# Maxima split on GpSimd and copied out by ScalarE, reciprocals of the groups on GpSimd

**Trace summary.** How to read it: one execution, slowest core, us unless ns; L and a number is a source line. 1 busy time by engine, 2 the same in 40 slices (tenths; PEclk the granted TensorE clock), 3 DMA queues, 4 the chain that set the end, 5 groups by cost and what they waited for, 6 DMA issues and landing times.

```text
span 697.2 us, 14678 instructions
## 1 busy us (share of the span) xinstructions
PE 639.1 (92%) x5428; PEld 318.7 (46%) x5428; DVE 600.3 (86%) x1261; ACT 376.0 (54%) x725; POOL 152.7 (22%) x218
## 2 busy tenths in 40 slices
PE   2999885985999999999999999999999998857997
PEld 2974342543344444444444444444444434753443
DVE  6468889898998999999999999999999936457887
ACT  1510000454037888888888888888888884220000
POOL 4161001465002222211221222222212212200000
PEclk9999998998559999999999999999999999657999
DMA  9000000145210111110111111111101042200112
GB/s 293 20 1 0 0 1 0 46 156 182 70 40 11 55 40 27 51 56 31 30 57 47 29 42 56 39 29 50 55 32 29 12 108 86 70 1 0 30 31 60
DMA packets 34083, 34.39 MB, mean 49 GB/s; under 512 B 9952, under 2 KB 24544, under 8 KB 34016
## 3 DMA queue, kind: packets, MB, share of 16 engines
q1 hardware_dynamic: 34016, 33.50, 16.0%
HBM read 22.11 MB, written 10.75 MB: 47 GB/s over the span
## 4 chain that ended last, share of the span: by engine, by line
PE 76%; DVE 13%; issue 4%; DMA 3%; ACT 1%; POOL 1%; SPq 1%; DVEq 0%; POOLq 0%; ACTq 0%
PE bank L1130 22%; PE bank L1112 17%; PE bank L1028 14%; PE bank L1099 10%; DVE pmax L898 5%; PE bank L985 3%; PE bank L1095 2%; PE bank L977 2%; PE bank L1038 1%; DVE stats L721 1%; DVE prob L847 1%; PE bank L1141 1%; DMA parts_dram<-parts 1%; PE bank L1015 1%; PE bank L1088 1%
## 5 line engine op out<-in xcount | busy, mean ns | idle before, releaser
L692 ACT ACTIVATE prob<-bank 128x512 f32<-128x512 f32 x576 | 312.8, 604 | 94.8 <-PE bank L1112 86.8
L898 DVE TENSOR_REDUCE pmax<-bank 128x1 f32<-128x512 f32 (+2 forms) x576 | 351.6, 676 | 9.9 <-PE bank L1099 9.8
L1099 PE MATMUL bank<-stack_k,stack_q 48*128 48x128 bf16 (+2 forms) x1280 | 205.7, 275 | 2.6 <-DVE pmax L898 2.4
L1112 PE MATMUL bank<-stack_q,stack_k 50*128 50x512 bf16 (+3 forms) x768 | 189.2, 333 | 0.1
L1130 PE MATMUL bank<-prob,v_st 128*32 128x256 f32 (+2 forms) x2304 | 185.4, 394 | 0.5 <-POOL prob L601 0.5
L601 POOL TENSOR_SCALAR_AFFINE_SELECT prob<-prob 128x512 f32<-128x512 f32 x128 | 80.2, 644 | 330.9 <-ACT prob L692 330.9
L1028 PE MATMUL bank<-xnt_all,ews 128*128 128x512 f32 x256 | 117.4, 616 | 8.0 <-DVE acc_odd L811 4.5
L1112 PEld LDWEIGHTS bank<-stack_q,stack_k 50*128 50x128 bf16 x768 | 54.1, 94 | 134.1 <-ACT prob L692 114.0
L1099 PEld LDWEIGHTS bank<-stack_k,stack_q 48*128 48x128 bf16 x1280 | 92.3, 97 | 32.9 <-DVE pmax L898 19.7
L1028 PEld LDWEIGHTS bank<-xnt_all,ews 128*128 128x128 f32 x256 | 49.6, 198 | 69.9 <-issue 56.8
L1130 PEld LDWEIGHTS bank<-prob,v_st 128*32 128x32 f32 x2304 | 45.7, 108 | 56.3 <-issue 42.0
(11 more groups left out here) (92 smaller groups left out, 399.3 us busy)
## 6 DMA issues: line engine op xcount, KB each, us to landing
parts_dram<-parts SPq DMA_DIRECT2D x16, 384.0 KB, 3.5
stack_q<-parts_dram SPq DMA_DIRECT2D x32, 96.0 KB
stack_k<-parts_dram SPq DMA_DIRECT2D x32, 96.0 KB
x_sb<-x SPq DMA_DIRECT2D x4, 512.0 KB, 6.1
stack_q<-parts_dram SPq DMA_DIRECT2D x32, 64.0 KB
stack_k<-parts_dram SPq DMA_DIRECT2D x32, 64.0 KB
y_dram<-y_sb SPq DMA_DIRECT2D x64, 32.0 KB
y_sb<-y_dram SPq DMA_DIRECT2D x8, 256.0 KB, 3.0
```

Source lines behind the costliest of these rows:

```text
L692: nc.scalar.activation(prob[:, s % N_PBUF, :], st_ps[s % N_RING][:], ACT.Exp, scale=SCALE).then_inc(exp_done, 1)
L898: ins = nc.vector.tensor_reduce(pmax[:, j, qt:pieces[-1][0] + 1:step, c:c + 1], work[w][:].rearrange("p (a t) -> p a t", t=tiles * P), AX. ...
L1099: ins = nc.tensor.matmul(work[w][:, col:col + tiles * P], stack_q[r][rows, j // 2, qt * P:(qt + 1) * P], stack_k[r][rows, j // 2, k0 * P:( ...
L1112: ins = nc.tensor.matmul(st_ps[s % N_RING][:, col:col + w], stack_k[r][rows, j // 2, kt * P:(kt + 1) * P], stack_q[r][rows, j // 2, q:q + ...
```

**Old kernel.**

| what | us |
|---|---|
| median of 3 runs (lowest to highest) | 699.25 (699.12 to 703.08) |
| profiled execution's own time | 698.91 |
| its span | 697.2 |
| TensorE matmul busy | 639.1 (92%) |
| VectorE busy | 600.3 (86%) |
| ScalarE busy | 376.0 (54%) |
| GpSimd busy | 152.7 (22%) |

**Task.**

```python
x = x + 0.5 * ffn(layernorm(x))     # x: 4 x 1024 x 128, fp32
x = x + attn(layernorm(x))
x = x + 0.5 * ffn(layernorm(x))

def attn(x):                        # 16 heads, latent 64, head size 8
    q, k, v = up-projections of x @ Wq_down, x @ Wk_down, x @ Wv_down
    q, k = second halves of the head rotated by position
    scores = q k^T / sqrt(8), causal
    return (softmax(scores) v) @ Wc

def ffn(x):                         # 8 experts, top 2 of the gate
    counts = how often each expert was chosen, over all tokens
    return sum over e of relu(x W_e + b_e) * counts[e] / total
```

**Patch.** GpSimd splits the negated maxima, untransposed, into two bf16 halves in SBUF (`m_split`); TensorE turns both by one bf16 product with an identity into a bank of the score ring, at slots 11 and 28; ScalarE copies that bank to `m_parts`. The extra entries of the maxima ring go, and its index becomes a plain count; the units run 10 ahead of the slots, not 11. The reciprocals of all groups but the last become a power of -1 on GpSimd, in its order after the second split and ahead of the masking of batch 6. The last group's stays a reciprocal on VectorE.

```diff
--- before.py
+++ after.py
...
-INVERT_SLOT = 25
...
-TURN_0 = UNITS.index((0, 0, None))
-TURN_1 = UNITS.index((-1, 1, None))
-HALF_ENDS = [i for i, (_, j, pieces) in enumerate(UNITS) if pieces == [(4, 0, 4)] and j % 2 == 0]
+N_UNIT = len(SCORE_UNITS)
+HALF_ENDS = [i for i, (j, pieces) in enumerate(SCORE_UNITS) if pieces == [(4, 0, 4)] and j % 2 == 0]
 
...
-AHEAD = 11
-TODO = [(1, i) for i in range(AHEAD, N_UNIT)] + [(2, i) for i in range(AHEAD)]
-TURN_SLOTS = [TODO.index((1, TURN_0)) - 1, TODO.index((2, TURN_1)) - 2]
-
-
...
-
...
+AHEAD = 10
+
+
+def unit_beside(n, s):
+
+    i = AHEAD + s
+    return n + 1 + i // N_UNIT, i % N_UNIT
+
+
+
+TURN_SLOTS = (11, 28)
+PROLOGUE_TURNS = [end + 3 for end in HALF_ENDS]
+S_RING = [("turn", 0, h) for h in range(2)]
+for _n in range(N_GROUP):
+    for _s in range(N_SLOT):
+        S_RING.append(("slot", _n, _s))
+        if _s in TURN_SLOTS and _n + 1 < N_GROUP:
+            S_RING.append(("turn", _n + 1, TURN_SLOTS.index(_s)))
+S_INDEX = {entry: index for index, entry in enumerate(S_RING)}
 
...
+        neg_one = sb("neg_one", [P, DEN_W])
...
-        m_parts = [sb(f"m_parts{h}", [2 * KT, 2, P], BF16) for h in range(2)]
+        m_split = [sb(f"m_split{h}", [P, 2, 2 * KT], BF16) for h in range(2)]
+        m_parts = [sb(f"m_parts{h}", [4 * KT, P], BF16) for h in range(2)]
...
             def load_maxima(n, r, h):
 
 
-                sp.wait_ge(unit_used, units_done(n, TURN_0) if h == 0 else units_done(n + 1, TURN_1))
+                sp.wait_ge(m_copied, 2 * n + h + 1)
                 for c in range(2):
                     sp.dma_start(stack_q[r][M_ROW + c:P:HALF_ROWS, h, :].rearrange("a (k t) -> a k t", t=P),
-                                 m_parts[h][:, c, :]).then_inc(m_loaded, 16)
...
+            nc.gpsimd.memset(neg_one[:], -1.0).then_inc(consts, 1)
...
+            def invert(n):
+                pool.wait_ge(den_loaded, 16 * HG * (n + 1))
+                atleast(pool, rec_written, 16 * n)
+                nc.gpsimd.tensor_tensor(rec[:], den[:], neg_one[:], ALU.pow).then_inc(rec_ready, 1)
+
+            def split_maxima(n, h):
+
+                pool.wait_ge(neg_max_ready, 2 * n + h + 1)
+                if n > 0:
+                    pool.wait_ge(st_ready, S_INDEX["turn", n - 1, h] + 1)
+                values = neg_max[:, h * 2 * KT:(h + 1) * 2 * KT]
+                nc.gpsimd.tensor_copy(m_split[h][:, 0, :], values).then_inc(m_hi, 1)
+                pool.wait_ge(m_hi, 2 * n + h + 1)
+                nc.gpsimd.tensor_tensor(m_split[h][:, 1, :], values, m_split[h][:, 0, :],
+                                        ALU.subtract).then_inc(m_lo, 1)
+
             def group(n, r, first=False):
-                last = n == N_GROUP - 1 if isinstance(n, int) else False
+                last = n == N_GROUP - 1
                 for b in MASKED:
                     atleast(pool, exp_done, N_SLOT * n + HG * (b + 1))
                     apart(pool, pool_passed)
@@ -601,12 +605,19 @@
                         ins = nc.gpsimd.affine_select(out=tiles, in_=tiles, compare_op=ALU.is_ge, fill=0.0, base=0,
                                                       pattern=[[0, HG], [1, P]], channel_multiplier=-1)
                     ins.then_inc(masked, 1)
+                    if b == 0 and not last:
+                        split_maxima(n + 1, 0)
                     if b == 4 and not last:
                         stage_values(n + 1, (r + 1) % N_RING)
...
+            def copy_maxima(n, h):
+                index = S_INDEX["turn", n, h]
+                act.wait_ge(st_ready, index + 1)
+                atleast(act, m_loaded, 4 * 16 * n)
+                nc.scalar.copy(m_parts[h][:], st_ps[index % N_RING][0:4 * KT, 0:P]).then_inc(m_copied, 1)
+
...
             def group(n, r, turn, first=False):
 
                 for s in range(N_SLOT):
-                    act.wait_ge(st_ready, N_SLOT * n + s + 1)
+                    index = S_INDEX["slot", n, s]
+                    act.wait_ge(st_ready, index + 1)
                     if s % HG == 0:
                         atleast(act, pv_done, N_BATCH * n + s // HG + 1 - N_PBUF // HG)
-                    nc.scalar.activation(prob[:, s % N_PBUF, :], st_ps[s % N_RING][:], ACT.Exp,
+                    nc.scalar.activation(prob[:, s % N_PBUF, :], st_ps[index % N_RING][:], ACT.Exp,
                                          scale=SCALE).then_inc(exp_done, 1)
+                    if s in TURN_SLOTS and n + 1 < N_GROUP:
+                        copy_maxima(n + 1, TURN_SLOTS.index(s))
                     for h in range(2):
                         if s == Y_COPY_SLOTS[h] and not first:
                             copy_outputs(n - 1, (r - 1) % N_RING, turn - (r == 0), h)
 
+            for h in range(2):
+                copy_maxima(0, h)
             group(0, 0, 0, first=True)
...
                     h = j // 2
-                    v.wait_ge(unit_used, units_done(n, i))
+                    v.wait_ge(unit_used, N_UNIT * n + i + 1)
+                    atleast(v, m_lo, 2 * n + h - 1)
...
                 for s in range(N_SLOT):
-                    for d, i in units_beside(s):
-                        if in_range(n + d, i):
-                            maxima_unit(n + d, (r + d) % N_RING, i)
-                    if s == INVERT_SLOT and not first and not last:
-                        invert(n - 1)
+                    of, i = unit_beside(n, s)
+                    if of < N_GROUP:
+                        maxima_unit(of, i)
...
-            def invert(n):
-                v.wait_ge(den_loaded, 16 * HG * (n + 1))
-                atleast(v, rec_written, 16 * n)
-                nc.vector.reciprocal(rec[:], den[:]).then_inc(rec_ready, 1)
...
-                    invert(N_GROUP - 1)
+
+                    v.wait_ge(den_loaded, 16 * HG * N_GROUP)
+                    v.wait_ge(rec_written, 16 * (N_GROUP - 1))
+                    nc.vector.reciprocal(rec[:], den[:]).then_inc(rec_ready, 1)
...
-            def maxima_unit(n, r, turn, i):
-                owner, j, pieces = UNITS[i]
-                w = (N_UNIT * r + i) % N_RING
+            def ring_free(index):
+
+                if index < N_RING:
+                    return
+                kind, n, i = S_RING[index - N_RING]
+                if kind == "turn":
+                    pe.wait_ge(m_copied, 2 * n + i + 1)
+                else:
+                    pe.wait_ge(exp_done, N_SLOT * n + i + 1)
+
+            def turn_maxima(n, h):
+                index = S_INDEX["turn", n, h]
+                ring_free(index)
+                pe.wait_ge(m_lo, 2 * n + h + 1)
+                nc.tensor.matmul(st_ps[index % N_RING][0:4 * KT, 0:P], m_split[h][:].rearrange("p c k -> p (c k)"),
+                                 ident_bf[:], start=True, stop=True).then_inc(st_ready, 1)
+
...
             def scores(n, r, s):
 
-                atleast(pe, exp_done, N_SLOT * n + s + 1 - N_RING)
+                index = S_INDEX["slot", n, s]
+                ring_free(index)
                 j, col = s % HG, 0
                 for kt, q, w in KINDS[s // HG]:
                     rows = rows_of(j, S_ROWS)
-                    ins = nc.tensor.matmul(st_ps[s % N_RING][:, col:col + w],
+                    ins = nc.tensor.matmul(st_ps[index % N_RING][:, col:col + w],
                                            stack_k[r][rows, j // 2, kt * P:(kt + 1) * P],
...
+                    of, i = unit_beside(n, s)
+                    if of < N_GROUP:
+                        maxima_unit(of, i)
+                    if s in TURN_SLOTS and n + 1 < N_GROUP:
+                        turn_maxima(n + 1, TURN_SLOTS.index(s))
                     for d, b, i in values_at(s):
                         if d == 0 or not first:
                             values(n + d, (r + d) % N_RING, b, i)
@@ -1164,9 +1189,11 @@
...
+                maxima_unit(k // N_UNIT, k % N_UNIT)
+                if k in PROLOGUE_TURNS:
+                    turn_maxima(0, PROLOGUE_TURNS.index(k))
...
```

More of the change, by code:

```diff
@@ L122 @@
     [(5, 0, 4)], [(4, 0, 4)]) for half in (1, 0)]
[L123 to L127, removed]
-TURN_0 = UNITS.index((0, 0, None))
-TURN_1 = UNITS.index((-1, 1, None))
-HALF_ENDS = [i for i, (_, j, pieces) in enumerate(UNITS) if pieces == [(4, 0, 4)] and j % 2 == 0]
+N_UNIT = len(SCORE_UNITS)
+HALF_ENDS = [i for i, (j, pieces) in enumerate(SCORE_UNITS) if pieces == [(4, 0, 4)] and j % 2 == 0]
 def reduced_column(pieces):
     return {1: 2, 2: 3, 4: 1}[pieces[0][2]]
-AHEAD = 11
-TODO = [(1, i) for i in range(AHEAD, N_UNIT)] + [(2, i) for i in range(AHEAD)]
-TURN_SLOTS = [TODO.index((1, TURN_0)) - 1, TODO.index((2, TURN_1)) - 2]
-def units_beside(s):
-    first = s + sum(slot < s for slot in TURN_SLOTS)
-    return TODO[first:first + (2 if s in TURN_SLOTS else 1)]
+AHEAD = 10
[11 more added lines that the diff above has]
+S_INDEX = {entry: index for index, entry in enumerate(S_RING)}
 def rows_of(j, rows):
```

(78 more changed lines are left out.)

**Outcome.** The edit cost 12.1% of the run time.

The changed kernel takes 786.03 us (median of 4 runs, 780.4 to 787.82) against 699.36 us: a ratio of 1.1205, 95% interval 1.1145 to 1.1265. The profiled execution of 785.48 us has a span of 783.8 us, 86.6 us longer than before.

What follows compares the result with a forecast made beforehand. VectorE was taken to bound the attention groups, busy 23.36 of 24 us. A group of 22.7 us plus 3.5 us idle gave 26.2, 2.1 more, times 14 groups: 30 us slower, 727 us, range 683 to 742.

Steps and rivals of the forecast that it cites:

- The relief of VectorE: Attention groups: two casts, two subtractions and a reciprocal leave VectorE, 1.44 us; a group falls from 24.0 to 22.7 us.
- The length of the power: GpSimd's power of -1 over 32 columns: estimated at 6 us, columns worked one after another, from 1,647 ns for 8.
- The rival that 1,647 ns is mostly a fixed cost: GpSimd's power of 32 columns takes 2 to 3 us, nothing waits, 681 to 688 us; faster by over 1%: chance 0.33.
- The wait in a group: At batch 6's masking TensorE waits 4.8 us, queued reductions cover about 1.2, VectorE idles about 3.5: group 26.2 us.
- The step that failed: TensorE's clock: TensorE after the wait for batch 6's masking: no clock change was mentioned, and no time was added for one.
- The sum: Attention groups: 22.7 + 3.5 = 26.2 us each, 2.1 more than now, times 14 groups: 30 us slower.
- The step that was left out: the last group: End of the kernel: no separate term for the last group or its loads; 2.1 us times 14 groups was all.

**Why the direction was right and the size wrong.**

**The main cause.** The power of -1 over 32 columns takes 5.43 us on GpSimd, begins only after the second split, and stands ahead of the masking of batch 6, for which TensorE then waits about 4.2 us in every group. With the reciprocals alone put back on VectorE, and all else of the change kept, the kernel took 686.85 us against 786.03 us. With the power kept and moved behind that masking, and the second half's maxima loaded ahead of the reciprocals' store, it took 710.51 us. The Trainium skill ("TensorE: Matmul & The Clock Gate", section "Architectural detail: the array is 16× 32×32, not 1× 128×128") has GpSimd as strict first in, first out for each of its own inner cores (Q7); the trace agrees, the masking of batch 6 starting at 427.32 us, as the power that began at 421.93 us ends.

**The relief of VectorE: right in kind, a little too large.** The prediction said that VectorE bounds the groups and that a group without the five small operations takes 22.7 us, 1.3 us less: 22.4 us of work and 0.3 us of gaps. With four of the five away, and the reciprocal back, a group took 23.07 us against 23.94 us, 0.87 us less, where the sum of the four operations is 1.09 us. VectorE's busy time fell by the same 0.87 us, from 23.27 to 22.40 us, and its gaps stayed at about 0.65 us, more than double the 0.3 us of the forecast. The one stretch of the changed kernel that comes before its first power took 22.91 us. That the turn in the score ring and the two copies cost nothing is not shown apart; none of it is seen in these times.

**The length of the power: right.** It was taken as 6 us from 1,647 ns for 8 columns; it is 5.43 us. The rival that 1,647 ns is mostly a fixed cost fell: (5.43 - 1.65) / 24 is 0.16 us for each column more, and about 0.4 us is left as fixed, if the exponents -0.5 and -1 cost the same.

**The wait in a group: a little too small.** The prediction put a group with the wait at 26.2 us: 22.4 us of work on VectorE, 0.3 us of gaps and 3.5 us in which VectorE idles. In a run that fills TensorE's wait with products that nobody reads, two groups of 13 kept the full clock, and took 27.0 us: VectorE was busy for 22.33 us, as forecast, and idle for 4.67 us, 3.78 us of it at the wait. TensorE's wait in the changed kernel, 4.17 us, was less than the 4.8 us forecast, and the queued reductions covered the forecast 1.2 us of it. But TensorE's first work after the wait is the value products, and VectorE's next unit comes 0.8 us after they start at full clock (487.95 to 488.76), 1.15 us in the changed kernel at the low one (428.60 to 429.75); this delay was not in the sum. Over 13 groups the wait without the clock costs 13 x (27.0 - 23.94) = 40 us.

**The step that failed: TensorE's clock.** The sum ran all work after the wait at the speed it had before, when the granted clock was 1.00 throughout the groups, and so put the price of the clock at nothing. In the changed kernel it falls to 0.50, the 1.2 GHz level, as the wait of 4.17 us ends or up to 1 us sooner, and stays there for 3.4 us in one group and about 6.8 us in the next; the groups take 28.5 us at a mean of 0.94 and 29.6 us at 0.88. Against the 27.0 us of a group at full clock, the mean of 29.21 us gives 13 x 2.2 = 29 us. The price of the clock was read in the run that fills the wait with unread products; that run did not prevent the fall in 11 groups of 13, so no run shows the whole kernel at full clock, and the 29 us rest on two groups. With the long wait gone (the reciprocals back on VectorE, the power alone added to the kernel before, or the power behind batch 6) the clock of the groups stayed at 1.00, so the fall goes with the wait. That TensorE's idleness in it is the reason is not shown: with the wait filled TensorE idled for 0.2 us of a group, and the clock fell all the same. The Trainium skill (the same page, section "Part 1: The HAM clock gate (the "warmup" mystery)") gives the array two states, 1.2 and 2.4 GHz, the lower one when idle. The trace of the changed kernel agrees on the levels, 0.50 and 1.00, and on a fall at the end of an idle stretch; the run with the filled wait shows a fall without one.

**The step that was left out: the last group.** The prediction counted groups alike. In the last one the outputs of other heads are loaded by the same DMA queue, behind the store of the reciprocals of the group before. The queue stood from 644.99 to 656.04 us until the power was done, and TensorE waited 12.75 us for the loads, against 2.56 us before the change. From the last maxima to the end the changed kernel needs 159.9 us, the one before 141.4, and the one with the reciprocals on VectorE 140.8; with the power alone added to the kernel before it was 155.4 us, and with the power moved behind batch 6, the last group's left in place, 157.2. So 14 to 16 us of these 18.5 go with the power in the last group; the rest was not taken apart, but this stretch also holds the wait of one more group for batch 6, 4.44 us.

**The sum.** 40 us of wait, net of VectorE's relief, 29 us of clock and 18.5 us of the last stretch are 87 us; the span grew by 86.6. The prediction had only the first, at 30 us. Its 727 us fits 14 x 2.1 us on top of the span of 697.2 us; on top of the time of 699.25 us they would give 729, a small slip beside the rest.

**What to carry to other kernels.**

Work moved to a mostly idle engine is priced by what stands behind it in that engine's order, not by the engine's share of busy time: against the group with the reciprocals on VectorE (23.07 us), the same 5.43 us on GpSimd cost 6.1 us a group ahead of one masking (29.21, about 2.2 us of it the clock) and 0.6 us behind it (23.67). When a change makes TensorE wait some us in a loop that had kept it full, look for the granted clock after the wait and add its price. And follow every semaphore that a moved operation signals into the DMA queue, the last iteration above all, where other loads may stand behind it.

**What was not expected of the hardware.**

- GpSimd's power takes 1.65 us for 128x8 and 5.43 us for 128x32, 0.16 us a column, where its masking takes 635 ns for 512 columns, and VectorE's reciprocal of the same 128x32 took 344 ns.
- A wait of 4.17 us on TensorE went with 3.4 us or more at the granted clock of 0.50. With unread products (48 rows, 512 columns) in that wait TensorE idled only 0.2 us a group, and the clock still fell to 0.50 in 11 groups of 13 and stayed at 1.00 in two.
